# Entry of the head stage: one product with M per pair of token tiles, and two sets of transpose banks

## The chip, the cores and the metric

One Trainium2 chip; the kernel runs on one core. The metric is the device time of one execution in microseconds (us). Shown beside it are the rows of one profiled execution, whose times count from the start of its span. TensorE, VectorE, ScalarE, GpSimd and SyncE stand in the rows as PE, DVE, ACT, POOL and SP; PEld is TensorE's weight load.

## The reference

Two sequences of 1024 tokens with 512 features pass a local attention, a mixture of experts, a second attention and the same experts again, each with a layer norm ahead and a residual sum behind. The change is in the second attention. There the two sequences are the two positions (S = 2) and the 1024 tokens the batch:

```python
    def _L0_attn_b_ref(tokens, weight_qkv, weight_proj):
        S, B, H = tokens.shape                        # 2, 1024, 512
        qkv = jnp.einsum('sbh,ph->sbp', tokens, weight_qkv)
        # 32 query heads, 8 key/value heads, 128 wide
        scores = jnp.einsum('bhsd,bhtd->bhst', q, k) * scale
        scores = jnp.where(causal, scores, jnp.finfo(scores.dtype).min)
        attn = jax.nn.softmax(scores, axis=-1)
        out = jnp.einsum('bhst,bhtd->bhsd', attn, v)
        out = out.transpose(2, 0, 1, 3).reshape(S, B, NUM_HEADS * HEAD_DIM)
        return jnp.einsum('sbe,he->sbh', out, weight_proj)
x = x + _L0_attn_b_ref(_layernorm(x, axis=-1), L0_attn_b_weight_qkv, L0_attn_b_weight_proj)
```

Position 0 sees itself alone, so its result is its value times the output projection. Position 1 sees both. With two positions the softmax is a sigmoid of the difference of the two scores.

## The kernel before

The 2048 tokens lie in `x_sb` as 16 tiles of 128 tokens by 512 features; tiles t and t + 8 (`ST` = 8) hold the same tokens of the two sequences. The second attention has two parts, each a block of its own with a barrier between.

`direct_part` (the entry) makes what needs no softmax. M is the product of value weights and output projection, summed over the heads, 512 x 512, so the value path of a position is its normalised input times M. `head_part` then makes scores, sigmoids and the projections of the weighted value difference, head group by head group, from `xT` (position 1, transposed) and `dT` (the difference of the two positions, transposed), and adds them to the tiles of position 1. Before the change the kernel writes position 1's result as v1 + p0 (v0 - v1), with dT = x0 - x1.

Products are made in three passes (`product3`, L63 to L67): each operand is split into a high part, rounded to the faster 32-bit format, and a low part with the rest; hi x hi, hi x lo and lo x hi are added up in one bank. ScalarE takes the high part (`take_hi`, L77), VectorE the low part (`take_lo`, L82).

`direct_part` loops over eight pairs of tiles. For pair t:

- GpSimd (`gather`) fetches the experts' rows of the stage before by four indirect DMAs into a ring of eight buffers; VectorE adds them to `x_sb` (`combine`, four additions on L685), and takes mean and variance (`moments`, L1428 to L1431).
- ScalarE takes the root (`root`, L1384), VectorE the reciprocal and shift (`scales`, L1436 and L1438), ScalarE the normalised tiles (`norm`, L1392, two of them).
- TensorE (`turn`) transposes both tiles (L1486, eight transposes) and makes the transposed difference by eight pairs of matmuls with the identity and its negative (L1488, L1489). The three results go to PSUM banks 0, 1 and 2, the same for every pair of tiles, and wait for `lo` of the pair before.
- ScalarE (`high`) and VectorE (`low`) take the high and low parts of the three into `x0T`, `xT` and `dT`.
- TensorE (`result`) multiplies `x0T` and then `xT` by M, 12 matmuls each, into banks 4 to 7 in turn; VectorE (`add`, L1451) adds the first to tile t and the second to tile t + 8.

The order on each engine is written out: TensorE does `turn(t)`, `result(t - 1)`; ScalarE `high(t - 1)`, `root(t)`, `norm(t)`; VectorE `combine(t)`, `moments(t)`, `low` of x0T of t - 1, `scales(t)`, `low` of xT and dT of t - 1, `add(t - 2)`. SyncE loads five weight pieces of the head part at the start; more follow in the head part.

Of the kernel before, what the change touches and what calls it, by code (L numbers as in the profile page):

```python
# [14 lines left out]
P = 128  # L15
SEQS, LEN, DM = 2, 1024, 512
TOK = SEQS * LEN
TILES = TOK // P
KT = DM // P
# [3 lines left out]
ST = LEN // P  # L23
# [51 lines left out]
def take_hi(act, hi, src):  # L75

    return act.activation(hi, src, ACT.Copy)  # L77


def take_lo(eng, lo, src, hi):  # L80

    return eng.tensor_tensor(lo, src, hi.bitcast(F32), ALU.subtract)  # L82
# [1247 lines left out]
def direct_part(nc, psum, sem, x_sb, ident, xT, dT, M, raw, piece_in, entry, dram):  # L1330

    with ExitStack() as ctx:
# [3 lines left out]
        nident = buf("nident", [P, P])  # L1336
        M_hi = buf("M_hi", [P, KT, DM], F32R)
# [9 lines left out]
        s = {n: sem("m_" + n) for n in names.split()}  # L1347
        XN0, XN1, DX = range(3)
        M_ps = [psum[:, 4 + c, :] for c in range(KT)]
        turn_ps = [psum[:, b, :].rearrange("p (k n) -> p k n", k=KT) for b in range(3)]  # L1350
        Y_BANKS = 4
        y_ps = [psum[:, 4 + b, :] for b in range(Y_BANKS)]

        into = (x0T, xT, dT)

        ORDER = [(t + ST * a, c) for t in range(ST) for c in range(TOPK) for a in range(SEQS)]
        PER = TOPK * SEQS
# [21 lines left out]
        @block.scalar  # L1379
        def _(act):  # L1380
            def root(t):
                act.wait_ge(s["var"], t + 1)
                cols = slice(t, t + ST + 1, ST)
                act.activation(std[:, cols], mv[:, cols, 1], ACT.Sqrt, bias=entry.eps[:, 0:1]).then_inc(s["std"], 1)  # L1384

            def norm(t):
                act.wait_ge(s["nbias"], t + 1)
                if t >= 2:
                    act.wait_ge(s["turned"], 3 * t - 3)
                for a in range(SEQS):  # L1390
                    at = t + ST * a
                    act.activation(xn[:, t % 2, a, :], x_sb[:, at, :], ACT.Identity, bias=nbias[:, at:at + 1],  # L1392
                                   scale=rstd[:, at:at + 1]).then_inc(s["xn"], 1)

            def high(t):
                for a in range(3):
                    act.wait_ge(s["turned"], 3 * t + a + 1)
                    take_hi(act, into[a][0][:, :, t * P:(t + 1) * P], turn_ps[a]).then_inc(s["hi"], 1)

            for c in range(KT):  # L1400
                act.wait_ge(s["M_sum"], c + 1)
                take_hi(act, M_hi[:, c, :], M[:, c, :]).then_inc(s["M_hi"], 1)
            for t in range(ST + 1):
                if t:
                    high(t - 1)
                if t < ST:
                    root(t)
                    norm(t)

        @block.vector  # L1410
        def _(dve):
            at = [0]

            def mark(ins):
                at[0] += 1
                ins.then_inc(s["vec"], 1)

            def combine(t):
                for n in range(PER * t, PER * t + PER):
                    dve.wait_ge(*entry.slot_in(0, n % RING, X_USES[n % RING] + n // RING + 1))  # L1420
                    if n % PER >= SEQS:
                        dve.wait_ge(*entry.at(0, "y_added", n - SEQS + 1))
                    add_y(dve, x_sb, yg[:, n % RING, :], entry.wts, *ORDER[n]).then_inc(entry.sems["y_added"], 1)

            def moments(t):
                dve.wait_ge(*entry.at(0, "y_added", PER * t + PER))
                for a in range(SEQS):
                    mark(dve.bn_stats(stats[:, t + ST * a, :], x_sb[:, t + ST * a, :]))  # L1428
                dve.wait_ge(s["vec"], at[0])
                mark(dve.bn_aggr(mv[:, t, :], stats[:, t, :]))  # L1430
                dve.bn_aggr(mv[:, t + ST, :], stats[:, t + ST, :]).then_inc(s["var"], 1)  # L1431

            def scales(t):
                dve.wait_ge(s["std"], t + 1)
                cols = slice(t, t + ST + 1, ST)
                mark(dve.reciprocal(rstd[:, cols], std[:, cols]))  # L1436
                dve.wait_ge(s["vec"], at[0])
                dve.scalar_tensor_tensor(nbias[:, cols], mv[:, cols, 0], -1.0, rstd[:, cols],  # L1438
                                         ALU.mult, ALU.mult).then_inc(s["nbias"], 1)

            def low(t, parts):
                for a in parts:
                    dve.wait_ge(s["hi"], 3 * t + a + 1)
                    cols = slice(t * P, (t + 1) * P)
                    take_lo(dve, into[a][1][:, :, cols], turn_ps[a], into[a][0][:, :, cols]).then_inc(s["lo"], 1)

            def add(t):
                for a in range(SEQS):
                    n = SEQS * t + a
                    dve.wait_ge(s["y_done"], n + 1)  # L1450
                    dve.tensor_tensor(x_sb[:, t + ST * a, :], x_sb[:, t + ST * a, :], y_ps[n % Y_BANKS],  # L1451
                                      ALU.add).then_inc(s["y_added"], 1)

            mark(dve.tensor_scalar(nident[:, :], ident[:, :], -1.0, None, ALU.mult))
            dve.wait_ge(s["M_made"], 1)
            for c in range(KT):
                dve.tensor_tensor(M[:, c, :], M[:, c, :], M_ps[c], ALU.add).then_inc(s["M_sum"], 1)
            dve.wait_ge(*entry.at(0, "wts", 1))
            for c in range(KT):
                dve.wait_ge(s["M_hi"], c + 1)  # L1460
                take_lo(dve, M_lo[:, c, :], M[:, c, :], M_hi[:, c, :]).then_inc(s["M_lo"], 1)
            for t in range(ST + 2):
                if t < ST:
                    combine(t)
                    moments(t)
                if 1 <= t <= ST:
                    low(t - 1, range(1))
                if t < ST:
                    scales(t)
                if 1 <= t <= ST:  # L1470
                    low(t - 1, range(1, 3))
                if t >= 2:
                    add(t - 2)

        @block.tensor
        def _(pe):
            def turn(t):
                for a in range(3):
                    if a < DX:
                        pe.wait_ge(s["xn"], 2 * t + a + 1)  # L1480
                    if t:
                        pe.wait_ge(s["lo"], 3 * t - 2 + a)
                    for c in range(KT):
                        cols = slice(c * P, (c + 1) * P)
                        if a < DX:
                            ins = pe.transpose(turn_ps[a][:, c, :], xn[:, t % 2, a, cols], ident[:, :])  # L1486
                        else:
                            pe.matmul(turn_ps[a][:, c, :], xn[:, t % 2, XN0, cols], ident[:, :], start=True, stop=False)  # L1488
                            ins = pe.matmul(turn_ps[a][:, c, :], xn[:, t % 2, XN1, cols], nident[:, :], start=False, stop=True)  # L1489
                    ins.then_inc(s["turned"], 1)  # L1490

            def result(t):
                pe.wait_ge(s["lo"], 3 * t + 3)
                if t == 0:
                    pe.wait_ge(s["M_lo"], KT)
                cols = slice(t * P, (t + 1) * P)
                for a, (hi, lo) in enumerate((x0T, xT)):
                    n = SEQS * t + a
                    if n >= Y_BANKS:
                        pe.wait_ge(s["y_added"], n - Y_BANKS + 1)  # L1500
                    for c in range(KT):
                        ins = product3(pe, y_ps[n % Y_BANKS], hi[:, c, cols], lo[:, c, cols], M_hi[:, c, :], M_lo[:, c, :],
                                       c == 0, c == KT - 1)
                    ins.then_inc(s["y_done"], 1)

            for g in range(M_SHARES, KVB):
                pe.wait_ge(entry.m_in[g % GT], 32 * (g // GT + 1))
                for c in range(KT):
                    ins = pe.matmul(M_ps[c], entry.xn[:, g % GT, c * P:(c + 1) * P], raw[:, g % GT, :],
                                    start=g == M_SHARES, stop=g == KVB - 1, skip_group_check=True)  # L1510
            ins.then_inc(s["M_made"], 1)
            pe.wait_ge(s["vec"], 1)
            for t in range(ST + 1):
                if t < ST:
                    turn(t)
                if t:
                    if t == 1:
                        pe.wait_ge(s["M_sum"], KT)
                    result(t - 1)

# [412 lines left out]
```

## Time and profile before

| | us |
|---|---|
| median of three executions | 1326.27 (1324.53 to 1326.44) |
| the profiled execution | 1325.74 |
| its span, first to last instruction | 1323.9 |
| TensorE busy (share of the span) | 1157.7 (87%) |
| VectorE busy | 763.6 (58%) |
| ScalarE busy | 470.7 (36%) |
| GpSimd busy | 385.4 (29%) |
| mean granted TensorE clock | 0.939 of 2.4 GHz |

The shares are means over stages with different limits. The entry of the head stage lies between about 575 and 652 us of the span. A granted clock of 1.00 is 2.4 GHz, 0.50 is 1.2 GHz; a value between is a mean over a stretch in which it changed.

### The profile page before, as it was taken

The page shows a single profiled execution, that of the slowest core. Times are in us where ns is not written, and L with a number is a line of the kernel's source. Part 1 is how long each engine was busy: PE and PEld are TensorE (multiplying, and loading weights), DVE is VectorE, ACT ScalarE, POOL GpSimd, SP SyncE. Part 2 cuts the span into 40 slices and gives each one's busy share as a digit, 9 for nine tenths or more (in the row PEclk, how much of TensorE's full clock was granted, in tenths as well). Part 3 has the DMA queues.
Part 4 walks back from the last instruction along what each step waited for, and adds up shares of the span by engine and source line. Part 5 has one row for each costly group of instructions (what it writes and reads, how often), then busy time and mean ns, then how long its engine had stood idle before and what let it go on. Part 6 is the DMA issues. An engine that isn't in the chain of part 4 may idle for free. (4 is left out here: it accounts for less than half of the span.)

```text
span 1323.9 us, 19636 instructions
## 1 busy us (share of the span) xinstructions
PE 1157.7 (87%) x6442; PEld 940.7 (71%) x6442; DVE 763.6 (58%) x1407; ACT 470.7 (36%) x1212; POOL 385.4 (29%) x338
## 2 busy tenths in 40 slices
PE   6998999999978799869899999999999998379920
PEld 5887787777755589548788888888888885279910
DVE  6301656565767344468586566666566677645444
ACT  3201787877763444134321212111121102154400
POOL 3001253544420544144021213222132100155246
PEclk9999999999998799879999999999999999679975
DMA  7000020111127676453121112112111003467467
GB/s 290 0 0 32 1 81 10 70 40 40 41 80 291 200 238 200 166 165 99 40 73 47 49 32 64 48 38 57 32 63 32 24 1 123 179 211 241 174 210 250
DMA packets 57370, 133.53 MB, mean 101 GB/s; under 512 B 9799, under 2 KB 10055, under 8 KB 56144
## 3 DMA queue, kind: packets, MB, share of 16 engines
q1 hardware_dynamic: 44656, 98.98, 22.1%
q0 software_dynamic: 12640, 33.58, 8.8%
q8 instruction: 45, 0.74, 0.2%
q14 instruction: 29, 0.24, 0.1%
HBM read 101.06 MB, written 39.32 MB: 106 GB/s over the span
## 5 line engine op out<-in xcount | busy, mean ns | idle before, releaser
L1721 DVE SCALAR_TENSOR_TENSOR x_sb<-psum,h_small,x_sb 128x512 f32<-128x512 f32 x256 | 191.6, 749 | 15.3
L935 POOL DMA_INDIRECT f_xg<-xn,f_idx x94 | 99.5, 1059 | 168.6 <-DVE f_idx L1096 90.0
L1271 PE MATMUL psum<-f_gu,f_xT 128*128 x752 | 108.4, 291 | 0.5
L548 POOL TENSOR_TENSOR a_prob<-a_prob,a_rsum 128x512 f32<-128x512 f32 x64 | 66.7, 1042 | 140.5 <-DVE a_rsum L478 140.1
L65 PE MATMUL psum<-h_q_hi,b_xT_hi 128*128 128x512 f32 x256 | 101.5, 396 | 1.6 <-DVE h_q_lo L82 1.6
L1271 PEld LDWEIGHTS psum<-f_gu,f_xT 128*128 128x128 f32 x752 | 98.7, 205 | 4.7 <-issue 3.0
L67 PE MATMUL psum<-h_q_hi,b_xT_lo 128*128 128x512 f32 x256 | 100.0, 391 | 0.0
L66 PE MATMUL psum<-h_q_lo,b_xT_hi 128*128 128x512 f32 x256 | 99.8, 390 | 0.0
L412 ACT ACTIVATE a_prob<-a_prob,a_shift 128x128 f32<-128x128 f32 x256 | 99.3, 397 | 0.7
L992 ACT ACTIVATE f_xT<-psum 128x512 f32<-128x512 f32 x94 | 55.9, 595 | 85.8 <-PE psum L1256 85.8
L1708 DVE TENSOR_TENSOR spare<-psum,spare 128x512 f32<-128x512 f32 x64 | 44.3, 692 | 69.5 <-PE psum L67 69.5
L1658 ACT ACTIVATE h_small<-h_small 128x4 f32<-128x4 f32 x64 | 13.1, 204 | 198.8 <-DVE h_small L1710 198.8
L1256 PE MATMUL psum<-ident,f_xg 128*128 128x128 f32 x376 | 62.9, 295 | 19.8 <-ACT f_xT L992 11.3
L631 PE MATMUL psum<-a_probT,a_vo 128*128 128x128 f32 x512 | 70.2, 280 | 4.4 <-ACT a_probT L403 2.3
L1256 PEld LDWEIGHTS psum<-ident,f_xg 128*128 128x128 f32 x376 | 50.1, 152 | 33.4 <-issue 12.8
L631 PEld LDWEIGHTS psum<-a_probT,a_vo 128*128 128x128 f32 x512 | 62.3, 191 | 10.9 <-ACT a_probT L403 10.6
L1150 DVE COPY f_yo<-psum 128x512 f32<-128x512 f32 x94 | 62.1, 684 | 12.4 <-PE psum L1297 11.7
L82 POOL TENSOR_TENSOR h_kv_lo<-f_raw,h_kv_hi 128x512 fp32r<-128x512 f32 x14 | 17.8, 1293 | 151.4 <-ACT h_kv_hi L77 151.4
L65 PE MATMUL psum<-c_xnT_hi,c_w_hi 128*128 128x512 f32 x144 | 58.5, 406 | 2.2 <-DVE c_xnT_lo L82 2.2
L67 PE MATMUL psum<-c_xnT_hi,c_w_lo 128*128 128x512 f32 x144 | 57.8, 401 | 0.0
L66 PE MATMUL psum<-c_xnT_lo,c_w_hi 128*128 128x512 f32 x144 | 57.5, 399 | 0.0
L82 DVE TENSOR_TENSOR f_hT_lo<-psum,f_hT_hi 128x512 fp32r<-128x512 f32 (+1 forms) x24 | 16.3, 681 | 70.2 <-ACT f_hT_hi L77 70.2
(231 smaller groups left out, 2855.3 us busy)
## 6 DMA issues: line engine op xcount, KB each, us to landing
y<-f_yo SPq DMA_DIRECT2D x94, 256.0 KB, 2.3
f_raw<-in_wB SPq DMA_DIRECT2D x80, 256.0 KB, 2.7
f_raw<-in_wpT SPq DMA_DIRECT2D x8, 1024.0 KB, 5.2
f_yo<-in_down SPq DMA_DIRECT2D x16, 512.0 KB, 4.9
f_gu<-in_gate_up SPq DMA_DIRECT2D x8, 896.0 KB, 9.5
xn<-f_xg SPq DMA_DIRECT2D x24, 256.0 KB, 3.2
out<-x_sb SPq DMA_DIRECT2D x8, 512.0 KB, 4.1
x_sb<-in_x SPq DMA_DIRECT2D x3, 1024.0 KB, 12.5
```

The source lines that it names most:

```text
L65: pe.matmul(out, w_hi, x_hi, start=first, stop=False)
L66: pe.matmul(out, w_hi, x_lo, start=False, stop=False)
L67: return pe.matmul(out, w_lo, x_hi, start=False, stop=last)
L412: act.activation(p, p, ACT.Exp, bias=shift[:, u % 2, m:m + 1], scale=SCALE_A, accum_out=sums[:, u % 2, m:m + 1]).then_inc(s["exp_done"], 1)
L548: pool.tensor_tensor(p, p, rsum[:, u % 2, :].unsqueeze(2).broadcast_to([P, HPS, P]), ALU.mult).then_inc(s["normed"], 1)
L631: ins = pe.matmul(out_ps[b % 2][:, 0:P], vo[:, t % 4, m * W:(m + 1) * W], probT[:, t % 2, m * P:(m + 1) * P], start=c == 0 and m == 0, sto ...
L935: pool.indirect_dma_start(out=xg[:, j % RING, :], out_offset=None, in_=xn_d, in_offset=bass.IndirectOffsetOnAxis(ap=idx[:, j:j + 1].bitcas ...
L992: act.activation(xTs[:, j % XT, :], xt_ps[j % 2], ACT.Copy).then_inc(s["xTs"], 1)
L1150: dve.tensor_copy(yo[:, j % STORES, :], y_ps[j % 3]).then_inc(s["yo"], 1)
L1256: ins = pe.transpose(xt_ps[j % 2][:, k * P:(k + 1) * P], xg[:, j % RING, k * P:(k + 1) * P], ident[:, :])
L1271: ins = pe.matmul(gu_ps[q % 2][:, j % QUAD, :], xTs[:, j % XT, k * P:(k + 1) * P], gu[:, ds(expert[j], 1), k * PAIR:(k + 1) * PAIR].squeez ...
L1721: dve.scalar_tensor_tensor(xt, psum[:, 4 + r, :], prob[:, t % 2, r:r + 1], xt, ALU.mult, ALU.add).then_inc(s["o_added"], 1)
```

## The change

Position 1's result is now written as v0 + p1 (v1 - v0). So `dT` is x1 - x0, and the product with M is made for `x0T` only: 12 matmuls per pair, whose one result is added to both tiles. `xT` is still made, since the head part needs it. The transposes and differences have two sets of three banks (0 to 2, 3 to 5) in turn and wait for the pair before the last; the products have two banks, 6 and 7. Turn 1 writes banks that held M, so the wait for `M_sum` stands ahead of it now.

```diff
-        turn_ps = [psum[:, b, :].rearrange("p (k n) -> p k n", k=KT) for b in range(3)]
-        Y_BANKS = 4
-        y_ps = [psum[:, 4 + b, :] for b in range(Y_BANKS)]
+        banks = [psum[:, b, :].rearrange("p (k n) -> p k n", k=KT) for b in range(6)]
+        Y_BANKS = 2
+        y_ps = [psum[:, 6 + b, :] for b in range(Y_BANKS)]
...
+        def turn_ps(t, a):
+
+            return banks[3 * (t % 2) + a]
...
             def add(t):
+                dve.wait_ge(s["y_done"], t + 1)
                 for a in range(SEQS):
-                    n = SEQS * t + a
-                    dve.wait_ge(s["y_done"], n + 1)
-                    dve.tensor_tensor(x_sb[:, t + ST * a, :], x_sb[:, t + ST * a, :], y_ps[n % Y_BANKS],
+                    dve.tensor_tensor(x_sb[:, t + ST * a, :], x_sb[:, t + ST * a, :], y_ps[t % Y_BANKS],
                                       ALU.add).then_inc(s["y_added"], 1)
...
-                    if t:
-                        pe.wait_ge(s["lo"], 3 * t - 2 + a)
+                    if t >= 2:
+                        pe.wait_ge(s["lo"], 3 * (t - 2) + a + 1)
                     for c in range(KT):
-                        cols = slice(c * P, (c + 1) * P)
+                        cols, out = slice(c * P, (c + 1) * P), turn_ps(t, a)[:, c, :]
                         if a < DX:
-                            ins = pe.transpose(turn_ps[a][:, c, :], xn[:, t % 2, a, cols], ident[:, :])
+                            ins = pe.transpose(out, xn[:, t % 2, a, cols], ident[:, :])
                         else:
-                            pe.matmul(turn_ps[a][:, c, :], xn[:, t % 2, XN0, cols], ident[:, :], start=True, stop=False)
-                            ins = pe.matmul(turn_ps[a][:, c, :], xn[:, t % 2, XN1, cols], nident[:, :], start=False, stop=True)
+                            pe.matmul(out, xn[:, t % 2, XN1, cols], ident[:, :], start=True, stop=False)
+                            ins = pe.matmul(out, xn[:, t % 2, XN0, cols], nident[:, :], start=False, stop=True)
...
-            def result(t):
-                pe.wait_ge(s["lo"], 3 * t + 3)
-                if t == 0:
-                    pe.wait_ge(s["M_lo"], KT)
+            def result(t, c):
+
+                if c == 0:
+                    pe.wait_ge(s["lo"], 3 * t + 1)
+                    if t == 0:
+                        pe.wait_ge(s["M_lo"], KT)
+                    if t >= Y_BANKS:
+                        pe.wait_ge(s["y_added"], SEQS * (t - Y_BANKS) + SEQS)
+                hi, lo = x0T
                 cols = slice(t * P, (t + 1) * P)
-                for a, (hi, lo) in enumerate((x0T, xT)):
-                    n = SEQS * t + a
-                    if n >= Y_BANKS:
-                        pe.wait_ge(s["y_added"], n - Y_BANKS + 1)
-                    for c in range(KT):
-                        ins = product3(pe, y_ps[n % Y_BANKS], hi[:, c, cols], lo[:, c, cols], M_hi[:, c, :], M_lo[:, c, :],
-                                       c == 0, c == KT - 1)
+                ins = product3(pe, y_ps[t % Y_BANKS], hi[:, c, cols], lo[:, c, cols], M_hi[:, c, :], M_lo[:, c, :],
+                               c == 0, c == KT - 1)
+                if c == KT - 1:
                     ins.then_inc(s["y_done"], 1)
...
             for t in range(ST + 1):
+                if t == 1:
+                    pe.wait_ge(s["M_sum"], KT)
                 if t < ST:
                     turn(t)
-                if t:
-                    if t == 1:
-                        pe.wait_ge(s["M_sum"], KT)
-                    result(t - 1)
+                for c in range(KT):
+                    if t:
+                        result(t - 1, c)
```

## Rows read from the trace of the kernel before

**Rows 1.** The page: granted TensorE clock in 40 equal slices, in tenths.

```profile
PEclk9999999999998799879999999999999999679975
```

**Rows 2.** Busy time by engine in one step of the loop; then clock, DMA share, GB/s.

```profile
606.10:614.25 8.15, 8.15 (x51) 7.13 (x49) 7.48 (x17) 3.52 (x7) 4.43 (x4) 1.00 0.46 131
```

**Rows 3.** Timeline of VectorE, one step: start, length, operation, idle time before it.

```profile
606.10 2.73 DVE L685 SCALAR_TENSOR_TENSOR x_sb<-m_yg,f_wts,x_sb 128x512 f32<-128x512 f32 x4
...
611.12 0.16 DVE L1438 SCALAR_TENSOR_TENSOR m_nbias<-f_mv,f_rstd 128x2 f32<-128x2 f32 x1
...
612.40 0.68 DVE L1451 TENSOR_TENSOR x_sb<-x_sb,psum 128x512 f32<-128x512 f32 x1
613.64 0.69 DVE L1451 TENSOR_TENSOR x_sb<-x_sb,psum 128x512 f32<-128x512 f32 x1 [0.57 <-PE psum L67]
614.25 2.73 DVE L685 SCALAR_TENSOR_TENSOR x_sb<-m_yg,f_wts,x_sb 128x512 f32<-128x512 f32 x4
```

**Rows 4.** Timeline of TensorE, the same step.

```profile
605.30 1.04 PE L1486 MATMUL psum<-ident,m_xn 128*128 128x128 f32 x8
606.17 0.39 PE L1488 MATMUL psum<-ident,m_xn 128*128 128x128 f32 x2
...
607.88 0.48 PE L65 MATMUL psum<-m_M_hi,m_x0T_hi 128*128 128x512 f32 x1
...
613.44 1.03 PE L1486 MATMUL psum<-ident,m_xn 128*128 128x128 f32 x8
```

**Rows 5.** Timeline of ScalarE, the same step.

```profile
608.16 0.60 ACT L77 ACTIVATE b_dT_hi<-psum 128x512 fp32r<-128x512 f32 x1 [1.14 <-PE psum L1489]
610.47 0.30 ACT L1384 ACTIVATE f_std<-f_mv,f_eps 128x2 f32<-128x2 f32 x1 [1.71 <-DVE f_mv L1431]
611.32 1.52 ACT L1392 ACTIVATE m_xn<-x_sb,m_nbias,f_rstd 128x512 f32<-128x512 f32 x2 [0.55 <-DVE m_nbias L1438]
```

**Rows 6.** Timeline of all engines, the first steps.

```profile
586.19 1.52 ACT L1392 ACTIVATE m_xn<-x_sb,m_nbias,f_rstd 128x512 f32<-128x512 f32 x2 [0.43 <-DVE m_nbias L1438]
...
587.05 1.36 PE L1486 MATMUL psum<-ident,m_xn 128*128 128x128 f32 x8 [2.12 <-ACT m_xn L1392]
...
588.25 0.49 PE L1488 MATMUL psum<-ident,m_xn 128*128 128x128 f32 x2
...
591.38 0.68 PE L65 MATMUL psum<-m_M_hi,m_x0T_hi 128*128 128x512 f32 x1
...
592.99 1.52 ACT L1392 ACTIVATE m_xn<-x_sb,m_nbias,f_rstd 128x512 f32<-128x512 f32 x2 [0.44 <-DVE m_nbias L1438]
...
594.64 0.69 DVE L1451 TENSOR_TENSOR x_sb<-x_sb,psum 128x512 f32<-128x512 f32 x1 [0.49 <-PE psum L67]
...
597.97 2.73 DVE L685 SCALAR_TENSOR_TENSOR x_sb<-m_yg,f_wts,x_sb 128x512 f32<-128x512 f32 x4
```

**Rows 7.** Timeline of GpSimd: the last gather issued behind 597.97.

```profile
603.83 1.00 POOL L678 DMA_INDIRECT m_yg<-y,f_posi  x1 [0.30 <-issue]
```

**Rows 8.** Timeline of all engines, last step and start of the head part.

```profile
630.50 2.73 DVE L685 SCALAR_TENSOR_TENSOR x_sb<-m_yg,f_wts,x_sb 128x512 f32<-128x512 f32 x4
...
637.84 1.03 PE L1486 MATMUL psum<-ident,m_xn 128*128 128x128 f32 x8
...
651.60 0.69 DVE L1451 TENSOR_TENSOR x_sb<-x_sb,psum 128x512 f32<-128x512 f32 x1 [2.03 <-PE psum L67]
...
653.99 0.50 PE L65 MATMUL psum<-b_dT_hi,h_kv_hi 128*128 128x512 f32 x1 [2.43 <-DVE h_kv_lo L82]
```

**Rows 9.** Busy times and clock by stretch, columns as in rows 2.

```profile
584.00:588.00 4.00, 1.83 (x11) 1.30 (x10) 2.18 (x6) 2.56 (x5) 1.72 (x2) 0.88 0.68 199
588.00:592.00 4.00, 4.00 (x22) 3.96 (x21) 3.93 (x9) 1.18 (x3) 2.62 (x3) 0.57 0.24 65
592.00:598.00 6.00, 6.00 (x32) 5.00 (x31) 3.03 (x8) 2.28 (x5) 1.82 (x2) 1.00 0.48 134
652.00:656.00 4.00, 2.01 (x9) 1.66 (x10) 2.18 (x4) 1.67 (x3) 0.00 (x0) 1.00 0.25 62
```

More of the change, by code:

```diff
@@ L1397, in high @@
                     act.wait_ge(s["turned"], 3 * t + a + 1)
-                    take_hi(act, into[a][0][:, :, t * P:(t + 1) * P], turn_ps[a]).then_inc(s["hi"], 1)
+                    take_hi(act, into[a][0][:, :, t * P:(t + 1) * P], turn_ps(t, a)).then_inc(s["hi"], 1)
             for c in range(KT):
@@ L1444, in low @@
                     cols = slice(t * P, (t + 1) * P)
-                    take_lo(dve, into[a][1][:, :, cols], turn_ps[a], into[a][0][:, :, cols]).then_inc(s["lo"], 1)
+                    take_lo(dve, into[a][1][:, :, cols], turn_ps(t, a), into[a][0][:, :, cols]).then_inc(s["lo"], 1)
             def add(t):
+                dve.wait_ge(s["y_done"], t + 1)
                 for a in range(SEQS):
-                    n = SEQS * t + a
-                    dve.wait_ge(s["y_done"], n + 1)
-                    dve.tensor_tensor(x_sb[:, t + ST * a, :], x_sb[:, t + ST * a, :], y_ps[n % Y_BANKS],
+                    dve.tensor_tensor(x_sb[:, t + ST * a, :], x_sb[:, t + ST * a, :], y_ps[t % Y_BANKS],
                                       ALU.add).then_inc(s["y_added"], 1)
```

## The prediction

> **What bounds the kernel now.** I read the page first, for where TensorE is short of work or of clock: in the slices of the head stage's entry it is at its full granted clock, but for the slice with the start of it [rows 1]. Then the busy times by stretch: one whole step of the loop over token tiles lasts 8.15 us, and TensorE is busy in all of it while VectorE is busy for 7.48 us and ScalarE for 3.52 us [rows 2]. So a step lasts as long as TensorE's instructions, and VectorE is the next limit, close behind. The timelines of the engines then give each part of a step. The reader should see in them that the starts of one engine's instructions are what adds up, since durations overlap (an addition of 0.69 us starts at 613.64 and the next operation at 614.25, 0.61 us later) [rows 3].
>
> TensorE's step: eight transposes and eight pairs for the difference from 605.30 to 607.88, 2.58 us, then 24 products from 607.88 to 613.44, 5.56 us [rows 4]. Together 8.14 us. VectorE's step, from the first gathered row block added at 606.10 to the next such start at 614.25, has one wait, of 0.57 us ahead of the second addition, for the last product [rows 3].
>
> **What the change does, part by part.**
>
> *Half the products go.* 12 of 24 per step, 5.56 / 2 = 2.78 us of TensorE. Its step is then 2.58 + 2.78 = 5.36 us.
>
> *The two additions stay,* both from one bank and behind one wait. In a steady step the product they need is that of two tiles back, done well ahead. VectorE's step is then: first addition at 612.40 - 606.10 = 6.30 us, the second 0.61 us later and the next step 0.61 us after that (as 613.64 to 614.25): 7.52 us [rows 3]. That is above 5.36 us, so VectorE sets the step, if none of its waits grows. The loop through the three engines: `scales` starts the shift at +5.02 us, ScalarE's normalisation begins at +5.22 [rows 3, 5]; TensorE started 0.86 us behind such a normalisation (586.19 to 587.05) and needed 1.20 us for the eight transposes, since the second tile arrived later [rows 6]; the pairs take 1.71 us at full clock (606.17 to 607.88) [rows 4]; ScalarE takes the difference 0.28 us behind (608.16) for 0.60 us and may then do the root [rows 5]. That is 5.22 + 0.86 + 1.20 + 1.71 + 0.28 + 0.60 = 9.87 us, or +2.36 in the next step, while the root is wanted at 610.47, +4.37 [rows 5]. Slack 2.0 us.
>
> *Two sets of transpose banks.* Before, a tile's transposes waited for the low parts of the tile before. With two sets this wait is for two tiles back. In the steady step it ended nothing (no idle time stands in TensorE's rows) [rows 4]. In the new order the old wait would end nothing either: VectorE's last low part of a step is done before the addition at +6.30 [rows 3], and the pairs that need its bank do not start before +7.28 (5.22 + 0.86 + 1.20, above). So 0 from either side.
>
> *The order of the difference's matmuls, its sign, the loop over c in `result`*: same instructions, same count, both inputs there: 0. Also 0 is the later `y_added` wait, for two tiles back.
>
> *Gathers.* GpSimd issues four per step, the last at 603.83, behind the row block added at 597.97 [rows 6, 7]; they are used two steps later, which is 15.0 us behind 597.97 instead of 16.3. Issue ends 6.9 us after it, so 8 us are left for landing: hidden. If that cover were gone, VectorE would wait at the start of a step.
>
> *Entry.* TensorE's work up to 591.38 does not change. The first product's 12 matmuls let the first addition go at 594.64, as before; the second follows at once and not after the other 12: next step's start at 594.64 + 0.61 + 0.61 = 595.86 instead of 597.97, gain 2.11 us [rows 6]. The tile for the next transposes is there, since its normalisation began at 592.99 and lasted 1.52.
>
> *Four steps.* From 597.97 to 630.50 it was 32.53 us [rows 6, 8]; 4 x 7.52 = 30.08, gain 2.45 us.
>
> *Last step and drain.* From 630.50 to the end of the last addition, 651.60 + 0.69 = 652.29, it was 21.79 us [rows 8]. Now the last turn starts at 5.22 + 0.86 = 6.08 and ends at 6.08 + 1.20 + 1.71 = 8.99; two results of 12 products, 5.56; 0.20 to the addition (613.44 to 613.64) [rows 3, 4]; 0.61 + 0.69 for the two of them, where before only one lay behind the last product. Sum 16.05 us, gain 5.74 us.
>
> Sum of these: 2.11 + 2.45 + 5.74 = 10.30 us. What follows starts with a barrier and then its own chain, and moves up as a whole.
>
> *The clock.* This is what the edit adds. TensorE, never idle in a step before, will now be idle for 7.52 - 5.36 - 0.33 (the later second tile, 1.20 - 0.87) = 1.8 us, and then has 1.2 us of transposes. The trace shows both outcomes for such a stretch. Behind an idle stretch of 2.12 us with eight transposes after it, the granted clock fell: 0.88 in the stretch that holds them, 0.57 in the next, though TensorE was busy throughout that one [rows 6, 9]. Ahead of the head stage it is idle for 2.43 us, with products on both sides, and the clock stays at 2.4 GHz, the full level [rows 8, 9]. A fall to 1.2 GHz cost the difference's pairs 591.38 - 588.25 = 3.13 us instead of 1.71: 1.42 us [rows 4, 6]. In a steady step the slack of 2.0 us takes this in. In the last one it doesn't: the drain is TensorE's own work from the turn on. I take one such fall on the path (the idle time in front of the last turn is followed by transposes, as in the first case): 10.30 - 1.42 = 8.88 us.
>
> The Trainium skill bears on which of the two rows applies (TensorE: Matmul & The Clock Gate, Part 4: PE-mode transpose): transposes in that mode do not count as busy time for the clock gate in the way matmuls do. By it the quiet stretch of each step is 3.0 us and not 1.8, and the sum is 8.88; were the transposes counted, 1.8 us is less than the 2.43 that did no harm, and the sum is 10.30. The trace agrees so far as the fall behind 587.05 goes.
>
> The profiled execution took 1325.74 us for a span of 1323.9; the median of the three others is 1326.27, within their spread (1324.53 to 1326.44), so I subtract from 1325.74: 1325.74 - 8.88 = 1316.9 us.
>
> **Rivals.**
> 1. *No fall on the path.* VectorE sets the steps and the last turn runs at full clock: 1325.74 - 10.30 = 1315.4 us. For it: the 2.43 us idle that did no harm. Chance 0.25.
> 2. *A second fall*, at the start of the head stage, whose idle stretch of 2.4 us stays but is met by chance in another place: another 1.42 us, 1318.3 us. For it: what is quiet there is longer than what a step has; against it: it held before. Chance 0.10.
> 3. *VectorE's step does not shrink.* The joint wait or the handoffs keep it at 8.14 us: only entry and drain gain, 2.11 + 5.74, less the fall: 6.43, 1319.3 us. Against it: the slack of 2.0 us, and the product needed is two tiles old. Chance 0.06.
> 4. *Slower, by the clock throughout.* If the idle time of every step brings back 1.2 GHz for all of TensorE's work, a step is 4.33 (587.05 to 591.38) + 2 x 2.78 = 9.89 us. The turns follow each other at 9.89, not 8.14, four times: +7.0; turn 3 would start at 594.44 + 9.89 = 604.3, before 605.30: -1.0; from turn 7 to the end 4.33 + 4 x 2.78 + 0.20 + 1.29 = 16.9 instead of 652.29 - 637.84 = 14.45: +2.5 [rows 6, 8]. Together +8.5, 1334.2 us. It decides once more than (8.14 - 5.36) / (9.89 - 5.36) = 61% of the work lies at the lower level. Against it: at 9.89 us per step TensorE has no idle time, and after the busy stretch from 587.05 on the full clock is back by 592 [rows 9]. Chance 0.03. [...]
> 5. *The change gives nothing,* because what follows waits for something else, as the weight pieces: 1325.7 us. Against it: the first pieces were loaded long before, and the first instruction of the stage on TensorE waits for VectorE alone [rows 8]. Chance 0.04.
>
> **How the numbers follow.** Forecast 1316.9 us, chance 0.52; rivals 0.25, 0.10, 0.06, 0.03, 0.04. The range reaches from rival 1 less the scatter of about 1 us between runs, 1314.4, to rival 2 with the same, 1319.3; rivals 3 to 5 are left out, with a little of the edges. A measurement of this kernel can tell 0.2%, 2.65 us, from no change. Forecast and rivals 1 to 3 are faster than that: 0.93; rival 5 is no change, 0.04; rival 4 slower, 0.03.
>
> **What the changed profile would show.** VectorE without idle time in the steps, starts of its gathered additions 7.52 us apart (8.14: rival 3; more: rival 4); TensorE with some 1.8 us idle ahead of the first transposes of a step; a granted clock under 1.00 in some stretches of this loop, and the pairs of the last turn spread over about 3.1 us (1.7: rival 1); the last addition about 9 us earlier and the same distance kept to the end of the kernel. What would make me wrong is a price of the lower clock that the slack doesn't take in, or a VectorE instruction that gets slower beside a TensorE that pauses.

## The result, and the profile after

The changed kernel took 1315.38 us (median of six, 1310.34 to 1319.5) against 1326.28 us before: ratio 0.992, 95% interval 0.9891 to 0.995, so 10.9 us less. Run once more with the experiments it took 1314.75 against 1324.24 us, ratio 0.9934 (0.9916 to 0.9952), 9.5 us less. The forecast was 1316.9 us, range 1314.4 to 1319.3.

The profiled execution is one of the short ones: 1310.34 us, 15.4 under the one of before. The starts of VectorE's gathered additions divide this difference. The second group starts at 578.50 before and at 574.20 after, 4.3 us earlier, though nothing that comes ahead of it was edited. From there to the end of the last addition it was 73.8 us before and is 62.8 after. Behind it both have the same time to the end of the span, 671.6 and 671.5 us. So 11.0 us lie in the loop and 4.4 outside it.

Timeline of VectorE in the changed kernel (the gathered additions are L685, the two with the product L1454, in the trace merged to one row):

```profile
574.20 2.73 DVE L685 SCALAR_TENSOR_TENSOR x_sb<-m_yg,f_wts,x_sb 128x512 f32<-128x512 f32 x4
...
582.44 2.73 DVE L685 SCALAR_TENSOR_TENSOR x_sb<-m_yg,f_wts,x_sb 128x512 f32<-128x512 f32 x4
...
590.95 2.73 DVE L685 SCALAR_TENSOR_TENSOR x_sb<-m_yg,f_wts,x_sb 128x512 f32<-128x512 f32 x4
...
605.94 2.73 DVE L685 SCALAR_TENSOR_TENSOR x_sb<-m_yg,f_wts,x_sb 128x512 f32<-128x512 f32 x4
...
610.96 0.17 DVE L1442 SCALAR_TENSOR_TENSOR m_nbias<-f_mv,f_rstd 128x2 f32<-128x2 f32 x1
...
612.24 1.27 DVE L1454 TENSOR_TENSOR x_sb<-x_sb,psum 128x512 f32<-128x512 f32 x2
613.43 2.73 DVE L685 SCALAR_TENSOR_TENSOR x_sb<-m_yg,f_wts,x_sb 128x512 f32<-128x512 f32 x4
...
620.92 2.73 DVE L685 SCALAR_TENSOR_TENSOR x_sb<-m_yg,f_wts,x_sb 128x512 f32<-128x512 f32 x4
...
635.68 1.29 DVE L1454 TENSOR_TENSOR x_sb<-x_sb,psum 128x512 f32<-128x512 f32 x2 [1.43 <-PE psum L67]
```

Against [rows 3]: the wait of 0.57 us ahead of the second addition is gone, and the step is 613.43 - 605.94 = 7.49 us. TensorE, in the same step and at the end:

```profile
604.53 1.36 PE L1489 MATMUL psum<-ident,m_xn 128*128 128x128 f32 x8 [1.58 <-ACT m_xn L1396]
605.73 0.39 PE L1491 MATMUL psum<-ident,m_xn 128*128 128x128 f32 x2
...
607.44 0.48 PE L65 MATMUL psum<-m_M_hi,m_x0T_hi 128*128 128x512 f32 x1
...
612.03 1.36 PE L1489 MATMUL psum<-ident,m_xn 128*128 128x128 f32 x8 [1.59 <-ACT m_xn L1396]
...
627.01 1.36 PE L1489 MATMUL psum<-ident,m_xn 128*128 128x128 f32 x8
...
638.68 0.50 PE L65 MATMUL psum<-b_dT_hi,h_kv_hi 128*128 128x512 f32 x1 [3.03 <-DVE h_kv_lo L82]
```

Where [rows 4] had no idle time, 1.58 us now stand ahead of this step's transposes (the row counts from the end of the last product; from start to start it is 612.03 - 607.44 - 2.78 = 1.8 us), and ahead of the head part 3.03 us instead of the 2.43 of [rows 8]. Busy times and clock by stretch (length, then busy time on PE, PEld, DVE, ACT, POOL, granted clock, DMA share, GB/s):

```profile
605.94:613.43 7.49, 5.85 (x38) 4.77 (x37) 7.39 (x16) 3.61 (x7) 4.42 (x4) 1.00 0.51 142
...
620.00:624.00 4.00, 3.95 (x21) 3.77 (x20) 3.97 (x7) 1.37 (x3) 0.00 (x0) 0.57 0.00 0
624.00:628.00 4.00, 3.96 (x22) 2.92 (x21) 3.93 (x11) 2.71 (x5) 0.00 (x0) 1.00 0.00 0
636.00:640.00 4.00, 1.32 (x6) 1.11 (x7) 2.87 (x5) 1.67 (x3) 0.00 (x0) 1.00 0.05 18
```

Compared with [rows 2], VectorE is busy for 7.39 of 7.49 us and TensorE for 5.85. From 620 to 624 us the granted clock was lower, in the turn of tile 6 and the products behind it. It held nothing up: VectorE's next two additions with the product start at 627.22, 6.30 us behind their group, and the last turn at 627.01, 6.09 behind it, as in the other steps.

The entry is best taken apart. Before the change, its third group of gathered additions started at 587.27 us:

```profile
587.27 2.73 DVE L685 SCALAR_TENSOR_TENSOR x_sb<-m_yg,f_wts,x_sb 128x512 f32<-128x512 f32 x4
```

After it, at 582.44. From the third group to the fourth it was 10.70 us and is 8.51, 2.19 less; no addition with the product comes ahead of the third. From the second to the third it was 8.77 and is 8.24. This piece goes with the clock: 584.00 to 588.00 has 0.88 before [rows 9] and the 4 us ahead of it 0.50, so the lower level ended near 585.0, 6.5 us behind the second group. In the changed kernel, and in banks_only (an experiment below that keeps both products), the rows are

```profile
576.00:580.00 4.00, 4.00 (x22) 3.92 (x20) 3.04 (x7) 1.20 (x2) 3.08 (x4) 0.57 0.63 191
```

```profile
580.00:584.00 4.00, 1.79 (x12) 1.63 (x12) 2.18 (x7) 1.80 (x4) 2.78 (x3) 0.88 0.65 184
```

By the same working the lower level ended 5.2 us behind the second group (574.20) in the first and 5.1 us behind it (575.87) in the other, where the piece is 8.18 us long. So 0.5 of the 11.0 us is scatter, and the edit gave 10.5.

### The profile page after: what moved, and what is told of

Same layout as the page of the kernel before. It is cut to its first block and busy times, and to the rows that moved or that the text cites. A ratio compares the mean times of both kernels' runs of the same rounds, so it can differ in the third digit from the quotient of the medians.

```text
span 1308.5 us, 19443 instructions
## 1 busy us (share of the span) xinstructions
PE 1134.6 (87%) x6346; PEld 920.6 (70%) x6346; DVE 764.1 (58%) x1407; ACT 471.2 (36%) x1212; POOL 384.8 (29%) x338
## 5 line engine op out<-in xcount | busy, mean ns | idle before, releaser
L1256 PE MATMUL psum<-ident,f_xg 128*128 128x128 f32 x376 | 62.6, 294 | 18.7 <-ACT f_xT L992 10.0
L631 PEld LDWEIGHTS psum<-a_probT,a_vo 128*128 128x128 f32 x512 | 62.3, 191 | 10.9 <-ACT a_probT L403 10.6
L1150 DVE COPY f_yo<-psum 128x512 f32<-128x512 f32 x94 | 62.2, 685 | 13.1 <-PE psum L1297 12.4
```

The lines of the kernel that those rows point to most:

```text
L631: ins = pe.matmul(out_ps[b % 2][:, 0:P], vo[:, t % 4, m * W:(m + 1) * W], probT[:, t % 2, m * P:(m + 1) * P], start=c == 0 and m == 0, sto ...
L1150: dve.tensor_copy(yo[:, j % STORES, :], y_ps[j % 3]).then_inc(s["yo"], 1)
L1256: ins = pe.transpose(xt_ps[j % 2][:, k * P:(k + 1) * P], xg[:, j % RING, k * P:(k + 1) * P], ident[:, :])
```

## The experiments

Two lengths are read from each profile: *loop*, from the start of the second group of gathered additions to the end of the last addition, and *head*, from the head part's first instruction (ScalarE's `h_kv_hi`) to TensorE's first product with `h_q_hi`.

| kernel | loop us | step us | head us | median us | ratio to before (95%) |
|---|---|---|---|---|---|
| before | 73.8 | 8.14 | 9.18 | 1326.28 | 1 |
| changed | 62.8 | 7.49 | 9.16 | 1315.38 | 0.992 (0.9891 to 0.995) |
| after_again | 63.3 | 7.49 | 11.99 | 1314.75 | 0.9934 (0.9916 to 0.9952) |
| after_third (one execution) | 62.8 | 7.49 | 9.20 | 1312.78 | |
| banks_only | 73.1 | 8.14 | 9.16 | 1325.12 | 0.9997 (0.9985 to 1.0009) |
| formula_only | 63.3 | 7.50 | 10.55 | 1317.43 | 0.9948 (0.9929 to 0.9968) |
| dve_more | 70.5 | 8.68 | 10.80 | 1324.27 | 1.0002 (0.999 to 1.0014) |
| filler | 63.2 | 7.49 | 11.95 | 1315.63 | 0.9926 (0.9898 to 0.9953) |
| no_transpose (one execution) | 73.7 | 8.68 | 10.78 | 1328.55 | |
| late_last | 74.1 | 8.14 | 10.80 | 1325.89 | 1.0003 (0.999 to 1.0015) |
| warm_end | 62.6 | 7.49 | 9.16 | 1314.32 | 0.9928 (0.9902 to 0.9953) |
| warm_again (one execution) | 63.2 | 7.49 | 9.20 | 1317.07 | |
| drain | 62.2 | 7.49 | 11.98 | 1314.09 | 0.993 (0.9904 to 0.9956) |
| best | 60.9 | 7.43 | 9.16 | 1313.08 | 0.9917 (0.9897 to 0.9938) |

The median of before was 1324.24 beside after_again, banks_only, formula_only and dve_more, 1323.86 beside warm_end, drain, best and no_transpose, and 1325.77 beside after_third, filler, late_last and warm_again.

### The changed kernel again: after_again and after_third

No edit.

> The changed kernel once more, unedited, five rounds. Theory (VectorE sets the step, the rest of the loop is as forecast): the gathered additions of VectorE start 7.5 us apart, from 1310 to 1320 us in all, 8 to 12 us under the kernel before. Rival (the wide spread of the six executions comes from the clock falling in the idle time that the change gives TensorE in this loop): the loop from the second step to the last addition lasts longer than 62.8 us by 1.4 us for each fall in it that reaches the path, and a slower execution shows more stretches at 1.2 GHz between 580 and 640 us. Other rival: the spread comes from stages that the edit does not touch; then the loop's length stays at 62.8 us and the difference lies ahead of 570 us or behind 640 us.

> The changed kernel a third time, one look: the loop from the second step to the last addition 62.6 to 63.4 us, steps of 7.49 us. If the falls at the start of the head part belong to the 3.03 us idle stretch, one is likely here too.

The loop is 63.3 and 62.8 us, the steps 7.49 us. In all kernels that leave the stages before the entry as they are, the second group starts anywhere from 574.2 to 580.5 us, and the time behind the loop is 671.5 to 676.2 us; the loops of one kernel differ by up to 0.6 us. So most of the spread lies outside the loop. Of the 5.0 us between the spans of after_again (1313.5) and of the changed kernel's first profile (1308.5), 2.3 lie ahead of the loop, 0.5 in it and 2.2 behind it; the mean granted clock is 0.936 against 0.943. But the second rival (only stages that the edit does not touch) holds for the first of these alone: the part behind the loop lies at the start of the head part, where the edit lengthened TensorE's idle stretch:

```profile
641.45 0.79 PE L65 MATMUL psum<-b_dT_hi,h_kv_hi 128*128 128x512 f32 x1 [3.03 <-DVE h_kv_lo L82]
```

```profile
640.00:644.00 4.00, 2.55 (x6) 2.07 (x7) 1.90 (x3) 1.67 (x3) 0.00 (x0) 0.59 0.37 114
644.00:648.00 4.00, 4.00 (x11) 3.09 (x11) 0.00 (x0) 1.03 (x3) 0.00 (x0) 0.56 0.26 83
```

Behind the same 3.03 us idle stretch the granted clock is at its lower level, 1.2 GHz, for most of these two stretches; a matmul takes 0.79 us where the changed kernel's first profile has 0.50, and the first query product comes at 11.99 instead of 9.16 us.

### The parts alone: banks_only and formula_only

banks_only keeps both products and the old sign:

```diff
...
-        turn_ps = [psum[:, b, :].rearrange("p (k n) -> p k n", k=KT) for b in range(3)]
-        Y_BANKS = 4
+        banks = [psum[:, b, :].rearrange("p (k n) -> p k n", k=KT) for b in range(6)]
+        Y_BANKS = 2
...
-                    if t:
-                        pe.wait_ge(s["lo"], 3 * t - 2 + a)
+                    if t >= 2:
+                        pe.wait_ge(s["lo"], 3 * (t - 2) + a + 1)
...
```

> The kernel before with the two sets of transpose banks, the later waits and two product banks, but with both products of M and the old sign. Theory (the second set ends no wait that was on the path): 8.1 us per step as before, within 1 us of the kernel before, 1326 us. Rival (the banks let TensorE run ahead and are a good part of the gain): 3 us or more faster than before.

Ratio 0.9997, and the step and its wait are those of before. VectorE:

```profile
619.05 2.73 DVE L685 SCALAR_TENSOR_TENSOR x_sb<-m_yg,f_wts,x_sb 128x512 f32<-128x512 f32 x4
...
626.57 0.69 DVE L1454 TENSOR_TENSOR x_sb<-x_sb,psum 128x512 f32<-128x512 f32 x1 [0.54 <-PE psum L67]
627.17 2.73 DVE L685 SCALAR_TENSOR_TENSOR x_sb<-m_yg,f_wts,x_sb 128x512 f32<-128x512 f32 x4
```

formula_only is the changed kernel with

```diff
-            return banks[3 * (t % 2) + a]
+            return banks[a]
...
-                    if t >= 2:
-                        pe.wait_ge(s["lo"], 3 * (t - 2) + a + 1)
+                    if t:
+                        pe.wait_ge(s["lo"], 3 * t - 2 + a)
```

> The changed kernel with one set of transpose banks and the old wait of one tile, the halved products and the common addition kept. Theory: the same as the changed kernel, 7.5 us per step, since the low parts are done 0.9 us before the pairs want their bank; the loop lasts 62.8 us, some 11 us under the kernel before. Rival (the second set is needed once the products are halved): steps of 7.8 us or more, and 2 us or more slower than the changed kernel.

Steps of 7.50 us and a loop of 63.3: the second set of banks gives nothing. Its median is 2.7 us above after_again's. The profiles put this ahead of the loop, where the two kernels are the same: its second group starts at 579.26 us and after_again's at 576.48, the loops last 63.3 us each, and behind the loop it is 0.7 us shorter. In this loop the clock fell once behind the entry, and the step that held the fall (from 596.57 to 604.06) is no longer than the others, nor is the next (to 611.56):

```profile
600.00:604.00 4.00, 2.08 (x11) 1.40 (x10) 3.93 (x11) 2.23 (x4) 2.81 (x3) 0.87 0.65 188
604.00:608.00 4.00, 4.00 (x24) 3.83 (x23) 3.97 (x7) 1.38 (x3) 2.12 (x2) 0.71 0.35 94
```

### What sets the step: dve_more and filler

```diff
                     mark(dve.bn_stats(stats[:, t + ST * a, :], x_sb[:, t + ST * a, :]))
+                    mark(dve.bn_stats(again[:, t + ST * a, :], x_sb[:, t + ST * a, :]))
```

> The changed kernel with both statistics of each step taken a second time into a buffer that nobody reads: 2 more operations of 0.66 us on VectorE per step. Theory (VectorE sets the step): steps of 7.49 + 1.32 = 8.8 us and the loop longer by 1.32 us for at least five of its steps, 7 to 10 us slower than the changed kernel. Rival (the waits through ScalarE and TensorE set the step): under half of it, below 4 us.

VectorE:

```profile
613.91 2.73 DVE L685 SCALAR_TENSOR_TENSOR x_sb<-m_yg,f_wts,x_sb 128x512 f32<-128x512 f32 x4
616.67 0.69 DVE L1433 BATCH_NORM_STATS2 f_stats<-x_sb 128x6 f32<-128x512 f32 x1
617.28 0.68 DVE L1434 BATCH_NORM_STATS2 m_again<-x_sb 128x6 f32<-128x512 f32 x1
...
622.59 2.73 DVE L685 SCALAR_TENSOR_TENSOR x_sb<-m_yg,f_wts,x_sb 128x512 f32<-128x512 f32 x4
```

The step is 8.68 us, 1.19 longer for two operations that start 0.60 us apart: all of their time, as VectorE's limit asks; only their size had been taken 0.06 too long. The whole gain is gone again (ratio 1.0002, 9.5 us above after_again). Not all of it is the statistics: here the clock fell in the last turn too.

```profile
639.00:643.00 4.00, 3.95 (x21) 3.76 (x20) 2.32 (x4) 1.39 (x3) 0.00 (x0) 0.57 0.02 4
```

From the last group of gathered additions to the end of the last addition it is 18.84 us, where the changed kernel has 16.05. That is 1.19 for the two operations and 1.60 for the fall: behind a longer idle stretch (2.77 us) the forecast's fall on the path did come.

filler is formula_only with, behind the product of tiles 0 to 5,

```diff
+        FILL = 2
...
+                    for k in range(FILL if t < ST - 2 else 0):
+                        product3(pe, psum[:, 3, :], x0T[0][:, k, cols], x0T[1][:, k, cols], M_hi[:, k, :], M_lo[:, k, :],
+                                 k == 0, k == FILL - 1)
```

> The changed kernel with one set of transpose banks and, behind each product up to tile 5, six more matmuls of 512 columns into a bank that nobody reads: TensorE's idle time in a step shrinks from 1.6 to some 0.3 us. Theory (falls of the clock in the loop are hidden by the slack): no fall in the loop, steps of 7.5 us as without it, median within 1.5 us of the changed kernel. Rival (the clock in the loop is worth something, or TensorE's room is smaller than it looks): steps change by over 0.1 us or the median by over 2 us.

```profile
619.97 1.36 PE L1490 MATMUL psum<-ident,m_xn 128*128 128x128 f32 x8 [0.23 <-ACT m_xn L1397]
```

```profile
606.39:613.88 7.49, 7.21 (x44) 5.90 (x43) 7.39 (x17) 3.62 (x7) 4.43 (x4) 1.00 0.50 139
```

With 1.36 us more on TensorE per step its idle time is 0.23 us, and the step stays 7.49: TensorE had that much room. Its profile has no fall behind the entry, and the loop is no shorter for it.

### Transposes and the clock: no_transpose

dve_more with

```diff
-                            ins = pe.transpose(out, xn[:, t % 2, a, cols], ident[:, :])
+                            ins = pe.matmul(out, xn[:, t % 2, a, cols], ident[:, :], start=True, stop=True)
```

> The kernel with doubled statistics, in which the clock fell in three of six idle stretches of the loop, with the eight transposes of a turn made as ordinary matmuls with the identity. If transposes do not count for the clock gate as matmuls do, the falls in the loop become fewer, none or one; if idle time alone decides, two to four of them as before. The step stays at 8.68 us in either case, since VectorE sets it.

Behind its entry the loop of dve_more had three falls; here there are three as well, at the same turns. One of them, first in dve_more, then in no_transpose:

```profile
604.00:608.00 4.00, 3.95 (x25) 3.71 (x24) 3.97 (x7) 1.68 (x3) 1.25 (x1) 0.68 0.28 78
```

```profile
604.00:608.00 4.00, 4.00 (x24) 4.00 (x23) 3.97 (x7) 1.49 (x3) 1.43 (x1) 0.58 0.25 72
...
624.00:628.00 4.00, 4.00 (x25) 3.70 (x25) 3.93 (x9) 1.23 (x3) 0.00 (x0) 0.86 0.02 4
```

The ordinary form is recorded as 16 matmuls for 8, so it even adds work and leaves 2.1 to 2.2 us idle instead of 2.8 ahead of those turns; the falls stay. The length of one idle stretch does not decide alone: 2.1 us brought falls here, and the 2.43 us of [rows 8], behind products without a pause, did not. The sentence of the Trainium skill that the prediction weighed (TensorE: Matmul & The Clock Gate, Part 4: PE-mode transpose), that transposes do not count as busy time in the way matmuls do, gets no support from this one pair of profiles: the clock falls without transposes too. The pair does not refute it either, since an idle stretch stayed ahead of each of these turns.

### The start of the head part: late_last, warm_end and warm_again

late_last is the kernel before with

```diff
-                    dve.wait_ge(s["y_done"], n + 1)
+                    dve.wait_ge(s["y_done"], SEQS * ST if t == ST - 1 else n + 1)
```

> The kernel before with one wait changed: the addition to tile 7 waits for the last product of tile 15 too, so that both last additions lie behind TensorE's last matmul, as in the changed kernel. TensorE's idle stretch ahead of the head part becomes 3.03 us instead of 2.43, all else is as before. Theory (this longer stretch is what lets the clock fall there): a fall at the start of the head part as in five of six profiles with the joint last additions, its first query product 10.5 to 12 us behind its start instead of 9.16, and the median 2 to 3 us above the kernel before. Rival (the fall comes from the lighter loop ahead of it): no fall, 0.6 us slower.

```profile
650.88 0.50 PE L65 MATMUL psum<-b_dT_hi,h_kv_hi 128*128 128x512 f32 x1 [3.03 <-DVE h_kv_lo L82]
```

```profile
652.00:656.00 4.00, 4.00 (x12) 3.13 (x11) 0.03 (x1) 0.79 (x2) 0.00 (x0) 0.57 0.57 187
```

The profile shows the fall and 10.80 us to the first query product, but the ratio is 1.0003 (0.999 to 1.0015): the expected 2 to 3 us did not come in the median.

warm_end and warm_again are the changed kernel with, behind TensorE's loop,

```diff
+            for c in range(2):
+                product3(pe, psum[:, 0, :], x0T[0][:, c, 0:P], x0T[1][:, c, 0:P], M_hi[:, c, :], M_lo[:, c, :],
+                         c == 0, c == 1)
```

> The changed kernel with 6 more matmuls of 512 columns on TensorE behind the last product, 1.36 us, into a bank that nobody reads; they run beside VectorE's last two additions (1.28 us). Theory: the change lengthened TensorE's idle stretch ahead of the head part from 2.43 to 3.03 us, and the fall of the clock there (three of the four profiles with halved products, up to 2.8 us) follows from it; with the stretch at about 1.7 us no profile shows a fall there, the head part's first query product comes 9.16 us behind its start, and the median is 1 to 2 us under the changed kernel, about 1313.5. Rival (the fall depends on chance alone and not on this stretch): a fall in some of the profiles of kernels with these matmuls, and the median stays at 1315 us.

> The changed kernel with the six unread matmuls at the end a second time, one look: no fall at the start of the head part, first query product 9.16 us behind its start.

```profile
640.09 0.50 PE L65 MATMUL psum<-b_dT_hi,h_kv_hi 128*128 128x512 f32 x1 [1.69 <-DVE h_kv_lo L82]
```

```profile
640.00:644.00 4.00, 3.91 (x17) 3.26 (x18) 1.24 (x3) 1.21 (x3) 0.00 (x0) 1.00 0.56 196
```

Over all profiles: with 3.03 us idle the clock fell there in seven of nine, with 2.43 us in none of two (before, banks_only), with 1.69 us in none of three (warm_end, warm_again, best). This points to the length of this stretch, though two profiles at 2.43 us are too few to call that length safe. A fall here seems to reach the end: from the loop's end to the end of the span the seven profiles with it took 673.0 to 676.2 us, on average 674.4, and the other seven 671.5 to 674.5, on average 672.5. In the medians it can't be told: warm_end is at 0.9928, the changed kernel at 0.992 and 0.9934.

### The drain, and a faster version: drain and best

```diff
             for t in range(ST + 2):
+                if t == ST - 1:
+                    low(t - 1, range(1))
...
-                if 1 <= t <= ST:
+                if 1 <= t <= ST and t != ST - 1:
                     low(t - 1, range(1))
...
-                if t < ST:
+                if t < ST - 1:
                     turn(t)
                 for c in range(KT):
                     if t:
                         result(t - 1, c)
+                if t == ST - 1:
+                    turn(t)
```

> The changed kernel with the product of tile 6 ahead of the last turn on TensorE, and its low part taken ahead of the last gathered additions on VectorE. Theory (in the drain TensorE's own work is the path, and it idles 1.6 us ahead of the last turn): the last turn starts 1 us later, but the end of the last addition comes 2.0 us earlier, loop 60.8 us instead of 62.8 to 63.3. Rival (the later turn delays the low parts and the additions wait for them): no gain or a loss.

```profile
622.45 2.73 DVE L685 SCALAR_TENSOR_TENSOR x_sb<-m_yg,f_wts,x_sb 128x512 f32<-128x512 f32 x4
...
636.16 1.28 DVE L1454 TENSOR_TENSOR x_sb<-x_sb,psum 128x512 f32<-128x512 f32 x2 [0.23 <-PE psum L67]
```

```profile
620.00:624.00 4.00, 3.51 (x18) 3.27 (x19) 4.00 (x8) 2.29 (x4) 0.00 (x0) 0.66 0.00 0
```

The loop is 62.2 us, not 60.8. The last group starts 8.10 us behind the one before, since the low part of tile 6 now stands ahead of it; behind it VectorE waits 0.36 us for the root. The clock fell from 621 us, in the turn of tile 6, and now that TensorE works without a pause from there to the end, the fall lies on the path. From this group to the end of the last addition it is 14.99 us. best adds the unread matmuls and one addition for both tiles:

```diff
-                for a in range(SEQS):
-                    dve.tensor_tensor(x_sb[:, t + ST * a, :], x_sb[:, t + ST * a, :], y_ps[t % Y_BANKS],
-                                      ALU.add).then_inc(s["y_added"], 1)
+                both = x_sb[:, t:t + ST + 1:ST, :]
+                dve.tensor_tensor(both, both, y_ps[t % Y_BANKS].unsqueeze(1).broadcast_to([P, SEQS, DM]),
+                                  ALU.add).then_inc(s["y_added"], 1)
...
```

> The changed kernel with three things: product of tile 6 ahead of the last turn, 6 unread matmuls at the end, and the two additions of a step as one instruction over both tiles. Theory: 2.0 us from the order, 1 to 2 us from the clock at the start of the head part, and 0.05 us per step from the joint instruction (1.20 us for two starts now; 1024 elements at the same rate and one fixed part); 3 to 4 us under the changed kernel, about 1311.5 us. Rival (an instruction over two far tiles with one operand read twice from PSUM is slower than two): steps over 7.5 us.

```profile
618.90 1.21 DVE L1454 TENSOR_TENSOR x_sb<-x_sb,psum 128x1024 f32<-128x1024 f32 x1
620.03 2.74 DVE L685 SCALAR_TENSOR_TENSOR x_sb<-m_yg,f_wts,x_sb 128x512 f32<-128x512 f32 x4
...
628.05 2.73 DVE L685 SCALAR_TENSOR_TENSOR x_sb<-m_yg,f_wts,x_sb 128x512 f32<-128x512 f32 x4
...
640.20 1.22 DVE L1454 TENSOR_TENSOR x_sb<-x_sb,psum 128x1024 f32<-128x1024 f32 x1 [0.30 <-PE psum L67]
```

No fall came behind this loop's entry, and it is the shortest, 60.9 us; its step is 7.43 us. From the last group to the end of the last addition it is 13.37 us, 1.6 less than in drain with the same order, nearly all of it the fall. The last two parts together, 8.02 + 13.37 us, are 2.15 us shorter than the changed kernel's 7.49 + 16.05 (about 0.1 of it for the joint additions), so without a fall the order gives the 2.0 us expected. The median of 1313.08 is 10.8 us under before, at 0.9917; the interval overlaps that of the changed kernel, so only the loop is shown to be shorter, not the whole.

## Why the prediction was right, and where it was not

- **Which engine sets the step.** TensorE before, VectorE after: shown from both sides by dve_more (VectorE's time comes out one for one) and filler (TensorE's does not). The step is 7.49 where 7.52 was summed.
- **The second set of banks: 0.** banks_only and formula_only show it. The order and the sign of the difference's matmuls, also put at 0, were in no run by themselves.
- **Entry, four steps, drain.** Forecast 2.11 + 2.45 + 5.74 = 10.30 us. The changed kernel's first profile has 590.95 - 574.20 = 16.75 for the entry against 19.47 (2.72), 620.92 - 590.95 = 29.97 against 32.53 (2.56), and 16.05 against 21.79 (5.74): 11.0. The drain fits to the hundredth. The entry looks mis-sized by 0.6 us, but of its 2.72 us only 2.19 come behind the third group, where 2.11 was summed; the other 0.53 is the piece that also varies without the edit (8.24 and 8.70 us in two executions of the changed kernel, 8.18 in banks_only). So the edit itself gave 2.19 + 2.56 + 5.74 = 10.5 us.
- **The clock, the step that failed.** The prediction took one fall in the last turn on the path, 1.42 us. In none of the eight profiles whose loop has halved products and VectorE's normal work (changed, after_again, after_third, formula_only, filler, warm_end, warm_again, drain) was the last turn slow; it was in dve_more and no_transpose, whose VectorE steps are longer. The idle stretches of the loop behind its entry brought a fall in five of the eight, once each, hidden by the slack as forecast but for drain. The place where falls did cost is that of rival 2, the start of the head part. Rival 2 let the idle stretch there stay at 2.4 us. I had counted the joint additions into the drain, but not that they also lengthen this stretch from 2.43 to 3.03 us. The price of 1.42 us was near for a short fall, 10.55 - 9.16 = 1.39 us in formula_only, and too low for the longer one of after_again, 2.83. So the forecast of 1316.9 us was 1.5 above the median with a term for the wrong place; without it stands rival 1, 1315.4 us at a chance of 0.25, and the median met that. That the forecast lies so near is in part luck: its clock term stood for falls of another place, which came in one of the changed kernel's three profiles.
- **The count of matmuls.** The difference takes four pairs of matmuls, each matmul recorded twice, not eight pairs; their time was taken from rows, so no number changes. (In the loop through the three engines 9.87 - 7.52 is 2.35 us, not 2.36; the slack of 2.0 us stays.)
- **Rivals 3, 4 and 5** are out: steps of 7.49 us, no loop held at 1.2 GHz, and what follows the loop moved up with it.

What stays open is how often the clock falls at the start of the head part in executions without a profile: late_last has the fall in its profile and no longer median. Why the clock fell at one idle stretch of the loop and not at the next, equal one, no run shows.

## What to carry to other kernels

When work is taken from the bounding engine, sum the next engine's step from the starts of its instructions: that sum (7.52 us, so 0.6 less per step) and not the removed work (2.78 us per step) gave the gain, and only the drain, where the first engine is alone, paid in full. Then look at each idle stretch that the change creates or lengthens on TensorE, also behind the loop, and ask whether a fall of the clock there would be on the path. Compare stretches of the profile, not totals, when the rest of the kernel scatters more than the effect.

## What the runs showed of the hardware

One addition over two tiles with its second operand read twice (128x1024) took 1.21 us where two of 128x512 took 1.27, and shortened the step by 0.06 us. A 128x128 transpose is recorded once and the ordinary float32 matmul with the identity twice; eight took 1.04 us in [rows 4] and, made as ordinary matmuls, 1.95 us in a step of no_transpose at full clock.
